# A graph layer's first dense pass in three parts along the receivers, each with its own threshold of link additions

## The chip, the cores and the metric

One core of one Trainium2 chip. The metric is the device time of one execution in microseconds; lower is better. Five engines run side by side (TensorE, VectorE, ScalarE, GpSimd, SyncE) and meet at semaphores.

## The reference, cut to what matters

Four layers on 3125 nodes of 256 features with 50000 edges, sorted by `dst`: a relational graph layer, a mixture of 8 experts (2 chosen), a second graph layer, a second mixture. The change touches the second graph layer and the order in which its edges are counted:

```python
row, col = (edge_index[0], edge_index[1])      # row = src, col = dst
deg = jax.ops.segment_sum(ones, row, num_segments=n)
denom = jnp.maximum(deg, 1.0)[:, None]
neigh_sum = jax.ops.segment_sum(X[col], row, num_segments=n)
neigh_mean = neigh_sum / denom
H = jax.nn.relu(X @ W_root + neigh_mean @ W_neigh + b)
diffs = jnp.abs(H[row] - H[col]) ** P          # P = 2
gg = jax.ops.segment_sum(diffs, row, num_segments=n) / denom
return jnp.tanh(gg)
```

## The kernel before

Nodes lie in 25 tiles of 128 (`T`, `P`). The second graph layer is computed with a dense matrix of link counts in DRAM, `links`, 25 x 128 x 25 x 128 floats: one block of 1.6 MB for each tile of `row` nodes, and in it, for each of 128 lanes, 25 columns of 128 (`A_ROW` = 3200 floats), one column for each tile of `col` nodes. Below, "senders" are the `col` side, over which a matmul contracts, and the change's "along receivers" splits those 25 columns.

*Filling `links`.* The 50176 edge places (50000 edges and padding) are held as 128 lanes x 392 columns (`C`). Edge e is at lane e // 392, column e % 392, so every column holds edges of all `dst` tiles. One addition (`add_links`, L499) is an indirect DMA of GpSimd that adds 128 numbers, one column of edges, into `links`. Four columns (`U`) are one batch, and a batch waits until all additions of the batches before have landed (L497). 98 batches in all: `ADDS_EARLY` = 9 ahead of the first expert stage, then, in each of its 56 slots (`slots(0)`, L528 to L535), one batch, or two in every third slot, 74 together; the last 15 follow the slots. In a slot GpSimd issues in this order: the gather of tokens four slots ahead (L512, after a wait for TensorE's transpose), the batch or two, the scatter of the results of two slots ago (L518, after a wait for `y_out`).

*After the slots.* SyncE loads the results back (`load_results`, L412), VectorE combines them into `x`, normalises (`layer_norm(3)`), and `root_parts` computes X @ W_root and X @ W_neigh tile by tile; the latter is split in three bf16 parts (`parts`, L334 to L340; a `first_part`, `second_part` by ScalarE, remainder and `third_part` by VectorE).

*First dense pass.* SyncE waits for all 392 additions (L435), then loads one 1.6 MB block for each tile (L448) into one of two buffers `links_f`; ScalarE turns it to fp16 (`turn_links`, L713); TensorE (`dense(n)`, n < 25, L933) runs 75 matmuls a tile, 25 columns x 3 parts of 256 or 257 numbers, into one PSUM bank; VectorE (`h_tiles`, L1352 on) takes degree, reciprocal, fused multiply-add and relu, and the result H is split again in three parts (L720, L692, L1334, L1340).

*Second dense pass.* After `square_parts`/`square_tiles` (H squared in three parts) the 25 blocks are loaded, turned and multiplied again (L935, 512 columns wide), and VectorE and ScalarE form the differences and the tanh (`diff_tiles`, `tanh_parts`). Between its matmuls TensorE transposes and routes finished tiles (`turn_unit`, `route_unit`), and ScalarE takes a square root when a group of tiles is done (`NORM_ENDS`, L734).

The names on the path: GpSimd's queue in the slots; then SyncE's wait at L435; then TensorE through both passes; then the second expert stage.

Of the kernel before, what the change touches and what calls it, by code (L numbers as in the profile page):

```python
# [21 lines left out]
P = 128  # L22
# [40 lines left out]
NORM_ENDS = (5, 10, 15, 20, 24, T)  # L63
ADDS_EARLY = 9
# [7 lines left out]
assert CODED + LAG <= KS and all(c % U == 0 for c in CODE_PARTS + LINK_PARTS) and LINK_PARTS[1] + LAG <= LATE * 2 * GB  # L72
assert T % TG == 0 and C % U == 0 and CG % U == 0 and CODED >= C and NP < 1 << BITS and A_SIZE + U * P < 1 << 24
# [3 lines left out]
def program(nc, a, out):  # L77
# [7 lines left out]
    with ExitStack() as ctx:  # L85
# [68 lines left out]
        deg = sb("deg", [P, 2, T])  # L154

# [74 lines left out]
        links_f = at(o, 2, A_ROW)  # L230
        links_h = at(o + 2 * A_ROW, 2, A_ROW, dt=F16)
        o += 3 * A_ROW
        w_layer1, bias1 = at(o, 2, 2 * D), at(o + 4 * D, D)
        rest = at(o + 5 * D, 2, D)
        square = at(o + 7 * D, 2, D)
# [6 lines left out]
        def sums_at(b):  # L242
# [37 lines left out]
        combined, root_mm, root_out, pre_out, h_out = map(  # L280
            sem, "combined root_mm root_out pre_out h_out".split())
# [17 lines left out]
        def perm_span(t, g):  # L299

            q, n, groups = (t - PERM_FROM) * 4 + g, CP // PB, (T - PERM_FROM) * 4
            return q * n // groups, (q + 1) * n // groups

# [32 lines left out]
        def _(sp):  # L336
# [10 lines left out]
            sp.dma_start(bit_of[:, :], a["c_bits"]).then_inc(consts_in, 16)  # L347
            sp.dma_start(dump[:, :], a["c_dump"]).then_inc(consts_in, 16)
# [86 lines left out]
            sp.wait_ge(links_added, 16 * C)  # L435
# [6 lines left out]
            for n in range(2 * T):  # L442
                if n >= 2:
                    sp.wait_ge(links_turned, n - 1)
                t = n % T
                if n > T and t - 4 in NORM_ENDS:
                    store_group(NORM_ENDS.index(t - 4))
                sp.dma_start(links_f[:, n % 2, :], links[t * A_TILE:(t + 1) * A_TILE, :].rearrange("(p c) o -> p (c o)", p=P)  # L448
                             ).then_inc(links_in[n % 2], 16)
            store_group(NORM_ENDS.index(24))  # L450
            sp.wait_ge(dense_mm, 2 * T)
            for k in range(2):
                for name, w in (("e1w1", e1w1), ("e1w2", e1w2)):
                    sp.dma_start(w[:, k, :].rearrange("p (e h) -> p e h", e=X),
                                 a[name][:, k * P:(k + 1) * P, :].rearrange("e c h -> c e h")).then_inc(e1_in, 16)
                sp.dma_start(e1b[:, k, :], a[f"e1b{k + 1}"].to_broadcast([P, X * D])).then_inc(e1_in, 16)
            store_group(len(NORM_ENDS) - 1)
# [316 lines left out]
        def _(pe):  # L774
# [286 lines left out]
            for n in range(2 * T):  # L1061
                dense(n)
# [583 lines left out]
```

## Time and profile before

| what | value |
| --- | --- |
| median of 3 runs | 2694.82 us (2691.73 to 2695.54) |
| the profiled execution | 2694.86 us, its span 2693.0 us |
| TensorE, VectorE, ScalarE, GpSimd busy | 78%, 37%, 34%, 51% |
| first expert slots | about 912 to 1649 us |
| end of the additions | 1789 us |
| first dense pass | 1798 to 2005 us |
| second dense pass | 2010 to 2453 us |

Times in the rows count from the start of the span. Busy shares are means over stages with different limits, so each stage is read by itself: by the chain of work that ended last, and by the timeline of the engine that the others wait for.

### The profile page before, as it was taken

To read this page: it belongs to the slowest core of one execution; us is meant where nothing else is said; L and a number is where in the kernel's file an instruction comes from. 1 tells how busy PE (TensorE), PEld (TensorE's weight loads), DVE (VectorE), ACT (ScalarE), POOL (GpSimd) and SP (SyncE) were. 2 spreads that over 40 slices of the span, in tenths; PEclk is the share of its full clock that TensorE was granted. 3 is DMA by queue.
4 is the path that set the end of the run, shared out by engine and by line. 5 is a ranking of instruction groups with operands and counts; after the bars stand their busy time and mean duration, and the time that the engine had idled before them with its cause. 6 is when DMAs were issued, how large, how long until landed. Compare 5 with 4: busy or idle time off the path is not lost.

```text
span 2693.0 us, 32265 instructions
## 1 busy us (share of the span) xinstructions
PE 2100.0 (78%) x9542; PEld 1246.2 (46%) x9543; DVE 996.7 (37%) x2282; ACT 903.1 (34%) x1949; POOL 1385.8 (51%) x1151
## 2 busy tenths in 40 slices
PE   2999699999996377766766772729999999995794
PEld 1544334444335255544544551328873444442573
DVE  6999544444444511111111114502233222125334
ACT  4777366666652011111111110314443222221331
POOL 0388677777776677877777776730000000000573
PEclk9999689899995699888888986869999999997897
DMA  3563567754447322222222224145542332312235
GB/s 117 201 143 104 205 232 276 264 172 147 116 100 173 67 18 19 22 19 19 20 18 20 19 20 109 1 114 205 196 171 98 108 108 93 107 65 104 74 97 177
DMA packets 160073, 291.92 MB, mean 108 GB/s; under 512 B 75285, under 2 KB 112936, under 8 KB 149983
## 3 DMA queue, kind: packets, MB, share of 16 engines
q1 hardware_dynamic: 69215, 208.21, 22.3%
q0 software_dynamic: 90752, 82.34, 16.6%
q8 instruction: 61, 1.00, 0.1%
q14 instruction: 45, 0.37, 0.1%
HBM read 200.26 MB, written 92.08 MB: 109 GB/s over the span
## 4 chain that ended last, share of the span: by engine, by line
PE 44%; POOL 25%; DVE 10%; DMA 9%; issue 8%; ACT 2%; SPq 2%; DVEq 0%; POOLq 0%; ACTq 0%
POOL links L499 19%; PE ps L935 14%; PE ps L933 8%; PE ps L882 6%; DMA arena<-rel_table,gidx 5%; PE ps L896 3%; PE ps L894 3%; DVE arena L1201 2%; DMA links<-shared,perm_pos 2%; PE ps L970 2%; PE ps L988 2%; POOL results L518 2%; POOL arena L487 2%; PE ps L838 2%; POOL hn L512 2%
## 5 line engine op out<-in xcount | busy, mean ns | idle before, releaser
L499 POOL DMA_INDIRECT links<-shared,perm_pos x392 | 619.7, 1581 | 198.1 <-issue 105.7
L512 POOL DMA_INDIRECT hn<-hn_table,tok_rows x112 | 110.4, 986 | 757.4 <-DVEq L1475 714.8
L487 POOL DMA_INDIRECT arena<-rel_table,gidx x416 | 405.2, 974 | 136.1 <-issue 76.8
L935 PE MATMUL ps<-arena 128*128 128x512 bf16 x1875 | 422.2, 382 | 12.0 <-DVE arena L1340 10.6
L637 ACT ACTIVATE ps<-ps,code_of 128x512 f32<-128x512 f32 x400 | 264.7, 662 | 201.5 <-PE ps L896 201.5
L882 PE MATMUL ps<-arena 128*128 128x256 f32 x832 | 283.1, 427 | 51.2 <-DMA arena<-rel_table,gidx 34.4
L984 PE MATMUL ps<-arena,hn 114*128 x560 | 171.8, 466 | 175.1 <-DVE hn L1524 169.0
L965 PE MATMUL ps<-arena,hn 128*128 x896 | 273.4, 458 | 29.2 <-issue 28.3
L935 PEld LDWEIGHTS ps<-arena 128*128 128x128 f16 x1875 | 180.2, 98 | 235.1 <-DVE arena L1340 21.2
L1304 DVE TENSOR_TENSOR hn<-hn,ps 128x256 f32 x416 | 175.2, 421 | 279.3 <-PE ps L882 178.7
L933 PE MATMUL ps<-arena 128*128 128x257 bf16 x1875 | 206.8, 273 | 57.9 <-ACT arena L713 57.9
L984 PEld LDWEIGHTS ps<-arena,hn 114*128 114x128 f32 x560 | 129.0, 236 | 217.3 <-issue 191.4
L965 PEld LDWEIGHTS ps<-arena,hn 128*128 128x128 f32 x896 | 166.2, 190 | 119.6 <-issue 43.9
L1531 DVE COPY hn<-ps 128x256 f32<-128x256 f32 x56 | 23.8, 425 | 532.8 <-DMA results<-hn,tok_rows 523.1
L933 PEld LDWEIGHTS ps<-arena 128*128 128x128 f16 x1875 | 182.7, 97 | 82.4 <-issue 58.7
L650 ACT COPY hn<-ps 128x256 f32<-128x256 f32 x112 | 41.7, 373 | 493.2 <-PE ps L955 493.2
L882 PEld LDWEIGHTS ps<-arena 128*128 128x128 f32 x832 | 164.3, 209 | 91.7 <-DMA arena<-rel_table,gidx 58.3
L477 POOL DMA_INDIRECT sorted_edges<-load,place x112 | 135.6, 1211 | 133.6 <-DVE place L1181 99.8
L896 PE MATMUL ps<-dedupe_h 128*128 128x512 f16 x400 | 164.6, 411 | 0.0
L894 PE MATMUL ps<-arena 32*128 32x512 f16 x400 | 162.4, 406 | 0.5 <-ACT ps L637 0.5
L713 ACT CAST arena<-arena 128x3200 f16<-128x3200 f32 x50 | 142.4, 2848 | 54.5 <-DMA arena<-links 54.5
L518 POOL DMA_INDIRECT results<-hn,tok_rows x112 | 113.9, 1017 | 46.2 <-issue 35.0
(230 smaller groups left out, 2465.8 us busy)
## 6 DMA issues: line engine op xcount, KB each, us to landing
arena<-links SPq DMA_DIRECT2D x50, 1600.0 KB, 6.6
links<-arena SPq DMA_DIRECT2D x25, 1600.0 KB, 6.6
rel_table<-arena SPq DMA_DIRECT2D x25, 1024.0 KB, 4.1
arena<-in_w SPq DMA_DIRECT2D x32, 341.0 KB, 4.4
arena<-results SPq DMA_DIRECT2D x16, 640.0 KB, 8.4
arena<-rel_table,gidx POOLq DMA_INDIRECT x416, 2.9
links<-shared,perm_pos POOLq DMA_INDIRECT x392, 3.0
hn_table<-hn SPq DMA_DIRECT2D x9, 640.0 KB, 3.9
```

The source lines that it names most:

```text
L487: pool.indirect_dma_start(gath[k % (2 * GB)], None, rel_table[:, :], bass.IndirectOffsetOnAxis(ap=gidx[:, k:k + 1], axis=0),).then_inc(gat ...
L499: pool.indirect_dma_start(links[:, :], bass.IndirectOffsetOnAxis(ap=link_i[:, k:k + 1], axis=0), shared[:, k:k + 1], None, compute_op=ALU.add,
L518: pool.indirect_dma_start(results[:, :], bass.IndirectOffsetOnAxis(ap=tok_rows[:, k + XB + 2, 1:2], axis=0), ys[:, k % 2, :], None, bounds ...
L637: act.activation(same, same, ACT.Relu, bias=code_of[:, 2:3], accum_out=shared[:, k:k + 1]).then_inc(same_in, 1)
L882: pe.matmul(sums_at(b), hot[:, b, :], gath[b], start=True, stop=True).then_inc(summed, 1)
L894: pe.matmul(to, codes[group, c * P:(c + 1) * P], codes[group, (c - u) * P:(c - u + U) * P], start=True, stop=False)
L896: pe.matmul(to, ident_h, before_h[:, (U - 1 - u) * P:(2 * U - 1 - u) * P], start=False, stop=True).then_inc(same_mm, 1)
L933: last = pe.matmul(ps[:, n % 2, 0:w], lhsT, parts[:, 0, part, c, 0:w], start=start, stop=stop)
L935: last = pe.matmul(ps[:, n % 2, :], lhsT, parts[:, :, part, c, 0:D], start=start, stop=stop)
L965: last = pe.matmul(ps[:, 2 * w + b, 0:HH], xsT[:, j, c, :], w13[:, 2 * w + c, bass.ds(e * H0 + b * HH, HH)], start=(c == 0), stop=(c == 1))
L984: last = pe.matmul(ps[:, 4, 0:D], hidT[0:n, j, c, :], w2[c][0:n, bass.ds(e * D, D)], start=(c == 0), stop=(c == NHC - 1))
L1304: dve.tensor_tensor(to, to, sums_at(b).unsqueeze(1), ALU.add).then_inc(added, 1)
```

## The change

Edges are laid down columns: edge e is at lane e % 128, column e // 128. Since `dst` is sorted, a column now holds 128 neighbouring edges, and the columns fill `links` in the order of its 25 sender columns. The first pass goes over these 25 columns in three parts (`CHUNKS`): 0 to 15, 16 to 21, 22 to 24, each for all 25 tiles. The loads are pieces of at most 13 columns. Part one's sums are copied to SBUF (`sums`), part two's added there, part three's added in `h_tiles`. VectorE computes (`columns_needed`, `route(0)`) after which addition all edges of part one, and of part two, are in, and SyncE reads these two numbers and waits for them; part three waits for all 392. In the slots each slot has one batch, so 33 batches follow them. The relu moves to ScalarE, the H parts run two tiles deep, the second pass loads and turns halves of 13 and 12 columns, and ScalarE copies a router unit ahead of the turn. At the end the last group of normalised rows is stored ahead of the bias loads.

```diff
+CHUNKS = ((0, 8, 16), (16, 22), (22, T))
+HALVES = (0, 13, T)
+PIECE = 13
...
-            sp.wait_ge(links_added, 16 * C)
+            def links_needed(j):
+                if j == len(CHUNKS) - 1:
+                    sp.wait_ge(links_added, 16 * C)
+                else:
+                    sp.wait_ge(links_added, sp.value_load(needs[0:1, j:j + 1], min_val=16 * U, max_val=16 * C))
...
+            sp.wait_ge(needs_out, 1)
+            for i, (n, c0, c1) in enumerate(pieces()):
+                if c0 == HALVES[0] and i >= PASS2 and n - 4 in NORM_ENDS:
+                    store_group(NORM_ENDS.index(n - 4))
+                for j in range(len(CHUNKS)):
+                    if i == first_piece(j * T):
+                        links_needed(j)
+                if i >= 2:
+                    sp.wait_ge(links_turned, i - 1)
+                sp.dma_start(links_f[:, i % 2, 0:(c1 - c0) * P],
+                             links[n * A_TILE:(n + 1) * A_TILE, :].rearrange("(p c) o -> p (c o)", p=P)[:, c0 * P:c1 * P]
+                             ).then_inc(links_in[i % 2], 16)
...
                     if l == 0:
-                        for _ in range(2 if k % 3 == 2 else 1):
-                            add_links(batch)
-                            batch += 1
+                        add_links(batch)
+                        batch += 1
...
             def h_parts():
-                turn_links(0)
+                last = first_piece(FIRSTS - T)
+                for i in range(last + 1):
+                    turn_links(i)
                 for t in range(T):
-                    turn_links(t + 1)
+                    turn_links(last + t + 1)
+                    act.wait_ge(h_raw, t + 1)
+                    act.activation(hn[:, t, :], hn[:, t, :], ACT.Relu).then_inc(h_out, 1)
                     act.wait_ge(h_out, t + 1)
                     act.copy(parts[:, 1, 0, t, 0:D], hn[:, t, :]).then_inc(first_part, 1)
-                    second(1, t, 1)
+                    if t:
+                        second(1, t - 1, 1)
+                second(1, T - 1, 1)
...
             def square_parts():
-                act.wait_ge(dense_mm, T)
+                turn_links(PASS2 + 1)
+                act.wait_ge(dense_mm, PASS2)
...
-                    if t + 1 < T:
-                        turn_links(T + t + 1)
-                    for u, _, _ in router_units(t):
-                        turn_unit(u)
+                    for half, (c0, c1) in enumerate(zip(HALVES, HALVES[1:])):
+                        for u, turn_c, _ in router_units(t):
+                            if c0 <= turn_c < c1:
+                                turn_unit(u)
+                        if t + 1 < T:
+                            turn_links(PASS2 + 2 * (t + 1) + half)
...
+            def first_dense(s):
+
+                if s >= 4:
+                    pe.wait_ge(pre_out, s - 3)
+                i, ends = first_piece(s), CHUNKS[s // T]
+                for c0, c1 in zip(ends, ends[1:]):
+                    pe.wait_ge(links_turned, i + 1)
+                    for c in range(c0, c1):
+                        for j, part in enumerate(range(NPART) if c < ends[-1] - 1 else (1, 2, 0)):
+                            w = D + 1 if part == 0 else D
+                            last = pe.matmul(ps[:, s % 4, 0:w], links_h[:, i % 2, (c - c0) * P:(c - c0 + 1) * P],
+                                             parts[:, 0, part, c, 0:w], start=(c == ends[0] and j == 0),
+                                             stop=(c == ends[-1] - 1 and j == NPART - 1))
+                    last.then_inc(dense_mm, 1)
+                    i += 1
...
+            pe.wait_ge(same_in, CODED)
+            for j in range(2):
+                last = pe.transpose(ps[0:1, 5, (j + 1) * P:(j + 2) * P], need_part[:, j:j + 1], ident)
+            last.then_inc(needs_mm, 1)
...
+            def columns_needed():
+
+                of = place[:, :].bitcast(F32)
+                for j in range(2):
+                    then(dve.scalar_tensor_tensor(of, bucket[:, 0, :], float(CHUNKS[j][-1]), col_need, ALU.is_lt, ALU.mult))
+                    ins = dve.tensor_reduce(need_part[:, j:j + 1], of, AX_X, ALU.max)
+                    if j:
+                        ins.then_inc(needs_part, 1)
+                    else:
+                        then(ins)
...
+            def chunk_sums(j):
+                for n in range(T):
+                    s = j * T + n
+                    dve.wait_ge(dense_mm, first_piece(s + 1))
+                    part = ps[:, s % 4, 0:D + 1]
+                    if j == 0:
+                        dve.tensor_copy(sums[:, n, :], part).then_inc(pre_out, 1)
+                    else:
+                        dve.wait_ge(pre_out, s - T + 1)
+                        dve.tensor_tensor(sums[:, n, :], sums[:, n, :], part, ALU.add).then_inc(pre_out, 1)
...
             def h_tiles():
+                for t in range(T + 2):
+                    if t < T:
+                        s, least = FIRSTS - T + t, deg[:, 1, t:t + 1]
+                        dve.wait_ge(dense_mm, first_piece(s + 1))
+                        dve.wait_ge(pre_out, s - T + 1)
+                        dve.tensor_tensor(sums[:, t, :], sums[:, t, :], ps[:, s % 4, 0:D + 1], ALU.add).then_inc(pre_out, 1)
+                        dve.wait_ge(pre_out, s + 1)
+                        then(dve.tensor_scalar(least, sums[:, t, D:D + 1], 1.0, None, ALU.max))
+                        then(dve.reciprocal(least, least))
+                        dve.scalar_tensor_tensor(hn[:, t, :], sums[:, t, 0:D], least, hn[:, t, :], ALU.mult, ALU.add
+                                                 ).then_inc(h_raw, 1)
+                    if 1 <= t <= T:
+                        rest_of_first(1, t - 1, hn[:, t - 1, :])
+                    if t >= 2:
+                        third(1, t - 2)
...
-        return v.reshape(P, C)
+        return np.ascontiguousarray(v.reshape(C, P).T)
```

## Rows read from the trace of the kernel before

**Rows 1.** The page, the chain that ended last, shares by engine and line.

```profile
PE 44%; POOL 25%; DVE 10%; DMA 9%; issue 8%; ACT 2%; SPq 2%; DVEq 0%; POOLq 0%; ACTq 0%
...
POOL links L499 19%; PE ps L935 14%; PE ps L933 8%; PE ps L882 6%; DMA arena<-rel_table,gidx 5%; PE ps L896 3%; PE ps L894 3%; DVE arena L1201 2%; DMA links<-shared,perm_pos 2%; PE ps L970 2%; PE ps L988 2%; POOL results L518 2%; POOL arena L487 2%; PE ps L838 2%; POOL hn L512 2%
```

**Rows 2.** The chain in order of time: start us, us, what.

```profile
1750.62 3.08 DMA links<-shared,perm_pos
...
1759.51 3.03 DMA links<-shared,perm_pos
...
1785.93 3.00 DMA links<-shared,perm_pos
...
1788.95 6.59 DMA arena<-links
...
1795.56 2.87 ACT arena L713
```

**Rows 3.** Timeline, end of the root stage: start, us, engine, line, operation.

```profile
1741.81 0.75 DVE L1340 TENSOR_TENSOR arena<-arena 128x256 bf16<-128x256 f32 x2
```

**Rows 4.** Busy time of L933 in the first pass; clock, DMA share last.

```profile
1798.40:2005.40 207.00, 206.76 (x1875) 182.73 (x1875) 0.99 0.56 202
```

**Rows 5.** Timeline of GpSimd in the slots.

```profile
1051.51 1.03 POOL L518 DMA_INDIRECT results<-hn,tok_rows  x1 [0.30 <-issue]
...
1054.15 1.60 POOL L499 DMA_INDIRECT links<-shared,perm_pos  x1 [0.30 <-issue]
...
1061.64 1.03 POOL L518 DMA_INDIRECT results<-hn,tok_rows  x1 [0.30 <-issue]
...
1080.46 1.03 POOL L518 DMA_INDIRECT results<-hn,tok_rows  x1 [0.30 <-issue]
```

**Rows 6.** Timeline of TensorE in the slots.

```profile
1593.31 4.00 PE L984 MATMUL ps<-arena,hn 114*128 x10 [10.37 <-DVE hn L1524]
...
1598.86 4.85 PE L965 MATMUL ps<-arena,hn 128*128 x16 [0.25 <-issue]
...
1607.43 4.85 PE L965 MATMUL ps<-arena,hn 128*128 x16 [0.25 <-issue]
```

**Rows 7.** Timeline of GpSimd behind the slots.

```profile
1649.00 1.56 POOL L499 DMA_INDIRECT links<-shared,perm_pos  x1 [0.30 <-issue]
...
1673.35 1.54 POOL L499 DMA_INDIRECT links<-shared,perm_pos  x1 [4.73 <-DMA links<-shared,perm_pos]
```

**Rows 8.** L499 from 1649 to 1690 us.

```profile
DMA to landing us min/median/max: 2.9/3.9/6.6
```

**Rows 9.** All engines, a window of the result loads; clock, DMA share last.

```profile
1649.00:1676.00 27.00, 0.00 (x0) 0.00 (x0) 19.72 (x49) 0.00 (x0) 15.20 (x10) 0.50 0.88 262
```

**Rows 10.** The page, DMA issues: KB each, us to landing.

```profile
arena<-links SPq DMA_DIRECT2D x50, 1600.0 KB, 6.6
...
hn_table<-hn SPq DMA_DIRECT2D x9, 640.0 KB, 3.9
```

**Rows 11.** Timeline of one H tile.

```profile
1947.89 0.16 DVE L1356 COPY deg<-ps 128x1 f32<-128x1 f32 x1 [5.03 <-PE ps L933]
...
1949.31 0.41 ACT L720 CAST arena<-hn 128x256 bf16<-128x256 f32 x1 [4.15 <-DVE hn L1362]
...
1950.64 0.42 DVE L1340 TENSOR_TENSOR arena<-arena 128x256 bf16<-128x256 f32 x1 [0.47 <-ACT arena L692]
```

**Rows 12.** All engines from 840 to 912 us.

```profile
840.00:912.00 72.00, 36.75 (x204) 34.80 (x204) 47.06 (x127) 11.19 (x28) 46.20 (x28) 0.50 0.40 76
```

**Rows 13.** Timeline of the second pass, tile 10.

```profile
2193.41 2.84 ACT L713 CAST arena<-arena 128x3200 f16<-128x3200 f32 x1
...
2196.67 0.58 PE L861 MATMUL ps<-rw,hT 128*128 128x8 f32 x4 [2.27 <-ACT hT L740]
```

**Rows 14.** Timeline of VectorE ahead of the edge sums.

```profile
277.58 0.59 DVE L1276 SCALAR_TENSOR_TENSOR lists<-ps,gloc 128x416 int32<-128x416 f32 x1
```

**Rows 15.** Timeline of GpSimd, start of the slots.

```profile
912.36 1.01 POOL L512 DMA_INDIRECT hn<-hn_table,tok_rows  x1 [3.42 <-DVEq L1475]
```

More of the change, by code:

```diff
@@ L72 @@
 assert CODED + LAG <= KS and all(c % U == 0 for c in CODE_PARTS + LINK_PARTS) and LINK_PARTS[1] + LAG <= LATE * 2 * GB
+assert all(b - a <= PIECE for ends in (*CHUNKS, HALVES) for a, b in zip(ends, ends[1:]))
 assert T % TG == 0 and C % U == 0 and CG % U == 0 and CODED >= C and NP < 1 << BITS and A_SIZE + U * P < 1 << 24
@@ L302, in perm_span, with pieces, first_piece @@
             return q * n // groups, (q + 1) * n // groups
+        def pieces():
+            return [(n, *span) for ends in (*CHUNKS, HALVES) for n in range(T) for span in zip(ends, ends[1:])]
+        def first_piece(s):
+            counts = [len(ends) - 1 for ends in (*CHUNKS, HALVES)]
+            return sum(counts[s2 // T] for s2 in range(s))
+        FIRSTS = len(CHUNKS) * T
+        PASS2 = first_piece(FIRSTS)
         def router_units(t):
@@ L440, in store_group @@
                              ).then_inc(hn_stored[1], 16)
[L442 to L449, printed above, removed]
+            sp.wait_ge(needs_out, 1)
[10 more added lines that the diff above has]
+                             ).then_inc(links_in[i % 2], 16)
             store_group(NORM_ENDS.index(24))
-            sp.wait_ge(dense_mm, 2 * T)
+            sp.wait_ge(dense_mm, len(pieces()))
             for k in range(2):
@@ L774, in _ @@
         def _(pe):
[L775 removed]
+            pe.wait_ge(consts_in, 160)
             pe.wait_ge(set_pool, 1)
@@ L926, in dense @@
                                 route_unit(u)
-                    order = range(NPART) if n >= T or c < T - 1 else (1, 2, 0)
-                    for i, part in enumerate(order):
-                        start, stop = c == 0 and i == 0, c == T - 1 and i == NPART - 1
-                        lhsT = links_h[:, n % 2, c * P:(c + 1) * P]
-                        if n < T:
-                            w = D + 1 if part == 0 else D
-                            last = pe.matmul(ps[:, n % 2, 0:w], lhsT, parts[:, 0, part, c, 0:w], start=start, stop=stop)
-                        else:
-                            last = pe.matmul(ps[:, n % 2, :], lhsT, parts[:, :, part, c, 0:D], start=start, stop=stop)
-                last.then_inc(dense_mm, 1)
+                        for part in range(NPART):
+                            last = pe.matmul(ps[:, n % 2, :], links_h[:, i % 2, (c - c0) * P:(c - c0 + 1) * P],
+                                             parts[:, :, part, c, 0:D], start=(c == 0 and part == 0),
+                                             stop=(c == T - 1 and part == NPART - 1))
+                    last.then_inc(dense_mm, 1)
+                    i += 1
             def place_tokens(l):
@@ L1060, in _ @@
             pe.wait_ge(third_part, T)
-            for n in range(2 * T):
-                dense(n)
+            for s in range(FIRSTS):
+                first_dense(s)
+            for n in range(T):
+                second_dense(n)
             turn_unit(T - 1)
@@ L1568, in _ @@
             dve.memset(zeros, 0.0).then_inc(zeros_set, 1)
+            columns_needed()
             edge_sums()
@@ L1578, in _ @@
             root_parts()
+            for j in range(len(CHUNKS) - 1):
+                chunk_sums(j)
             h_tiles()
```

85 lines of the change are left out of this document (43 added, 42 removed).

## The prediction, made before the changed kernel was timed

> **What bounds the kernel now.** I read the chain of work that ended last first, then the same chain in order of time, then GpSimd's timeline through the expert stage, and then the stages on each side. The chain's shares name TensorE, but a quarter of the span is GpSimd, nearly all of it the additions into `links` at L499 [rows 1]. In order of time the link is bare: the last addition is issued at 1785.9 us, lands at 1788.95, the first tile of `links` lands 6.6 us later, ScalarE turns it in 2.9 us, and only then does the first dense pass start [rows 2]. Everything else that this pass needs is ready at 1742.6, when the last third part of the root stage is written [rows 3]. So the wait for all 392 additions costs 56 us there, and the pass is then 1875 matmuls in 206.8 us at the full clock of 2.4 GHz [rows 4].
>
> The additions cost a second time, in the slots of the first experts. A slot of one batch (one gather of tokens, four additions, one scatter of results) takes GpSimd 10.1 us; a slot of two batches takes 18.8 us [rows 5]. The difference, 8.7 us, is four issues of 1.85 us and 1.3 us more of waiting for the landing of the batch before. TensorE's slot is 8.6 us, from one first matmul of the hidden layer to the next [rows 6], so GpSimd sets the pace in both kinds; after a double slot TensorE has stood still for 10.4 us [rows 6].
>
> **The slots (removed here, added behind).** 18 of the 56 slots lose their second batch: 18 x 8.7 = 157 us. What is behind them and depends on them (results back, combine, layer norm, root stage) moves forward by 157: the root stage ends at 1585.6, the tail of additions starts at 1649.0 - 157 = 1492.0. Can a row of single slots hold 10.1? The two singles between doubles do, and TensorE's 8.6 leaves 1.5 us. At half clock (1.2 GHz) a slot would cost 17 us, but it would then run without a break, and the stretch in which it does so was granted 0.99 [rows 4].
>
> **The additions' end.** 33 batches instead of 15 follow the slots. In the quiet stretch one takes 8.9 us (four issues, then a landing of 3.0) [rows 2]. The old kernel has issued two of its tail by 1673.35 [rows 7] and then one every 8.9, so (1742.6 - 1673.35) / 8.9 = 8 more and 10 in all by the end of the root stage; 23 are left at 1585.6; alone they would end at 1585.6 + 23 x 8.9 = 1790, as before. The work is conserved; it only no longer holds the dense pass. But now the loads of the pass run beside them. With the result loads beside them, at a DMA share of 0.88, landings reach 6.6 us and two batches take 12.2 each [rows 7 to 9]. The dense loads take 0.56 [rows 4]. Bounds for a batch: 8.9 and 12.2. I take 2.0 us extra of the possible 3.3, in proportion to 0.56 / 0.88, for the 18 batches that fall beside loads: additions end at 1790 + 36 = 1826.
>
> The Trainium skill, in "DMA: Bandwidth & Descriptors", section "SWDGE vs HWDGE vs iDMA", says that each DMA engine takes turns between the queues fed by GpSimd and by the hardware path. The longer landings beside the result loads agree; by a strict turn for every packet the extra would go to the upper end and the sum to 2572 + 18 x 1.3 = 2595.
>
> **Part one and two of the pass.** They need 64 and 88 batches (receiver sums over edges sorted by sender tile: 32664 edges lie below tile 16 and 44993 below tile 22, 128 to a column). 9 + 55 = 64 are issued before the last slot ends, so part one starts when the root stage ends. A matmul takes 206.8 / 1875 = 0.110 us. Part one: 25 x 48 x 0.110 = 132 us. Its pieces are 512 KB. From 640 KB in 3.9 us and 1600 KB in 6.6 us [rows 10] a load is 2.1 + 2.8 us per 1000 KB: 3.5 us for 512, 3.2 for 384, 2.6 for 192. A turn, from 0.41 us for 256 columns and 2.85 for 3200 [rows 2, 11], is 1.04, 0.83 and 0.5 us. Two buffers let a load start when the piece two before it is turned, so two pieces cost 3.5 + 1.04 + 0.1 = 4.65 us, less than the 5.3 of their matmuls. With additions beside it I allow 4 us in all: 136. Part two: 25 x 18 x 0.110 = 50 us, but the loop is (3.2 + 0.4 + 0.83 + 0.1) / 2 = 2.27 a tile: 57 us. Together they end at 1585.6 + 193 = 1779, before 1826. Batch 88 is done at about 1585.6 + 13 x 10.9 = 1727, as part two begins. VectorE's copies and additions (0.42 a tile) lie beside the matmuls. So parts one and two have 47 us of cover; past that they cost.
>
> **Part three with the H tiles.** Now nothing hides VectorE. Its tile was 3.2 us in a row (L1356 to L1340) [rows 11]. The new one has an addition 0.46, two small ones of 0.19, the fused one 0.52, remainder and third part at 0.35 to 0.45 each when they need not wait (the order now runs two tiles deep): 2.0 to 2.2 us. ScalarE has turn, relu, cast, second part: 0.5 + 3 x 0.41 = 1.7 and gaps. TensorE has 9 matmuls, 1.0 us, 2.0 at half clock; in the stretch after the edge sums, where it stops and starts in the same way, it was granted 0.50 [rows 12], which would make a loop of about 2.6. Bounds 1.95 and 3.2 (no overlap at all); I take 2.3. The pass ends at 1826 + 2.6 + 0.5 + 1.0 + 0.2 + 24 x 2.3 = 1886 where it ended at 1798.5 + 206.8 = 2005.3 [rows 2, 4]: 119 us earlier.
>
> **Second pass.** Same matmuls, bound by TensorE. Before, the router's unit waited 2.27 us behind a 2.84 us turn of links, which came after the square root of the norm group [rows 13]; now the unit is copied first. It occurs at tiles 10, 15 and 20: 3 x 2.27 = 6.8 us off. The extra turn ahead of the squares costs about 1.5 us and the shorter turn after them gives 1.3 back: nothing. SP's half loads have whole tiles of time.
>
> **New waits.** On SP the two thresholds stand behind the result and weight loads and ahead of nothing but the loads of the pieces, so they delay only those. ScalarE has all the turns of parts one and two queued ahead of its first relu; VectorE's first H tile follows them too, so nobody else is late. TensorE waits for the last count of equal edges ahead of its two transposes; that count belongs to the edge sums just done.
>
> **Small things.** `columns_needed` puts four VectorE instructions over 392 columns (at most the 0.59 of [rows 14] each) ahead of the first one-hots: 2.2 us, at worst all on the path; the two transposes and the reduction in `route(0)` 0.6. The new order of edges changes which addresses are gathered and scattered, not a count or a shape; I take it at nothing, and price it below. The bias loads at the end are waited for by nobody until 30 us later.
>
> **Sum.** 2694.86 (the profiled execution, whose median of runs is 2694.82) - 119 - 6.8 + 2.8 = 2572 us.
>
> **Rivals.**
> 1. Additions undisturbed by the loads: the tail ends at 1790, and the pass 36 us earlier: 2536; with part three at 1.95 a tile, 2528. For it: the adds move almost no bytes. Chance 0.22.
> 2. Small pieces wait on their loads. If a piece of any size landed in the 6.6 us of a whole tile, part one were 50 x 3.9 = 194, part two 94, part three 25 x 3.6 = 90: end at about 1965, 2650 us. Part one is slowed from a landing of 4.2 us on, but its cover of 47 us must go first; what is likely of it, with additions at 12.2 and part three at 3.2, adds up to 2572 + 40 + 22 = 2634. Chance 0.13 for 2600 to 2635. The same page of the Trainium skill ("Anatomy of one DMA" and "Rules for kernel authors") gives a fixed cost of about 2 us per DMA and advises one large transfer over many small: an estimate by it is 100 more loads x 2 us = 200 us if none were hidden. The rows' intercept of 2.1 us agrees, and the two buffers hide it in the loop above.
> 3. The other sign: additions slowed by where they go. A column now holds 128 edges of about 8 senders in one tile, so its targets share 8 rows of each receiver block. If a landing takes X us more, the tail pays 33 X, the early nine 9 X - 3.4 (GpSimd idled 3.4 before the slots, [rows 15]), and each slot what exceeds its 1.5 us of slack (the last addition is issued 1.85 before the scatter at 1051.51, lands 3.0 later, and the next slot's first is issued at 1054.15 [rows 5]). The gain of 123 is gone at 98 X - 87 = 123, X = 2.15, a landing of 5.2. At 6.0 the time is 2572 + 207 = 2779. For it: nothing in the trace, whose columns spread over all tiles. Chance 0.05 for slower, 0.09 for 2635 to 2690.
> 4. It doesn't do what it says: a threshold that asks for all columns would hold part one until 1790, then 136 + 57 + 60: end at 2043, 2729 us. The counts above speak against it: 0.03.
>
> Forecast 0.45 (2550 to 2600); 0.03 is left for below 2528. The range 2530 to 2635 leaves out 0.2. A difference of 0.2% is about what can be told from none. Faster 0.92, same 0.01, slower 0.07.
>
> **What would show it.** Results scattered every 10.1 us through all slots, the last near 1491; dense matmuls beginning near 1586 while L499 goes on; additions ending near 1826, at 10 to 11 us a batch; a gap in TensorE of some 50 us before part three; H tiles 2.0 to 2.6 us apart; no 2.3 us stalls at tiles 10, 15, 20. The prediction fails if landings of additions in the quiet slots are above 4.5 us, or slots longer than 10.5.

## The result and the profile after

The changed kernel takes 2576.39 us, median of 4 runs (2572.47 to 2580.69), against 2694.55 (2691.73 to 2695.54, 4 runs) for the kernel before: a ratio of 0.9566, 95% interval 0.9551 to 0.9581. The forecast was 2572. The profiled execution took 2578.38 us with a span of 2576.6, so 116.4 us of span went away.

The page of the changed kernel: busy time by engine, then the chain that ended last by engine and by line, then two kinds of DMA issues (KB each, us to landing).

```profile
PE 2076.2 (81%) x9544; PEld 1220.2 (47%) x9545; DVE 1016.4 (39%) x2313; ACT 932.0 (36%) x2074; POOL 1387.5 (54%) x1151
...
PE 41%; POOL 24%; DVE 12%; DMA 11%; issue 8%; ACT 2%; SPq 2%; DVEq 0%; POOLq 0%; ACTq 0%
POOL links L532 19%; PE ps L984 15%; PE ps L924 6%; DMA links<-shared,perm_pos 6%; PE ps L938 4%; PE ps L936 4%; DMA arena<-rel_table,gidx 3%; DVE arena L1259 3%; PE ps L1022 2%; PE ps L1040 2%; POOL results L551 2%; POOL hn L545 2%; PE ps L880 2%; DVE arena L1256 1%; DVE arena L1262 1%
...
arena<-links SPq DMA_DIRECT2D x50, 512.0 KB, 4.4
...
arena<-links SPq DMA_DIRECT2D x25, 384.0 KB, 3.5
```

The first pass (8% of the chain of before, L933 [rows 1]; L964 now) is no longer among its costly lines, while the additions (L532, once L499) still hold 19% and their landings have gone from 2% to 6%. The chain still runs through the additions; what has changed is the work done beside them. Milestones, from the timelines of both kernels (us from the span's start):

| event | before | after | moved | forecast |
| --- | --- | --- | --- | --- |
| edge sums end | 825.4 | 830.3 | +4.9 | +2.2 |
| root stage ends | 1742.6 | 1590.8 | -151.8 | -157 |
| all additions landed | 1788.9 | 1838.3 | +49.4 | +37 (1826) |
| first pass ends | 2005.3 | 1898.1 | -107.2 | -119 |
| from there to the end of the second pass | 447.9 | 437.8 | -10.1 | -6.8 |
| from there to the end of the span | 239.8 | 240.7 | +0.9 | 0 |

**Slots.** GpSimd's timeline, where [rows 5] showed a slot of 18.8 us (one in three had two batches):

```profile
1042.46 1.03 POOL L551 DMA_INDIRECT results<-hn,tok_rows  x1 [0.30 <-issue]
...
1052.55 1.03 POOL L551 DMA_INDIRECT results<-hn,tok_rows  x1 [0.30 <-issue]
...
1062.66 1.03 POOL L551 DMA_INDIRECT results<-hn,tok_rows  x1 [0.30 <-issue]
```

Every slot takes 10.1 us; the last result is scattered at 1495.55, 152.2 us earlier than before, which is the 157 of the forecast less the 4.9 by which the stage ahead ended later.

**Part one.** The end of the root stage (the row that answers to [rows 3]) and the first matmuls of the pass:

```profile
1590.03 0.75 DVE L1409 TENSOR_TENSOR arena<-arena 128x256 bf16<-128x256 f32 x2
...
1591.31 5.42 PE L964 MATMUL ps<-arena 128*128 128x257 bf16 x48 [2.40 <-ACT arena L746]
```

The first tile's 48 matmuls follow the last third part at once, while 23 batches of additions are still to come. What the two do to each other is in three windows: parts one, two and three. Columns as in [rows 4]: window, its length, busy time of TensorE, of its weight loads, of VectorE, ScalarE and GpSimd, granted clock, DMA share, GB/s.

```profile
1591.00:1735.00 144.00, 133.13 (x1200) 115.53 (x1200) 10.64 (x25) 51.27 (x50) 80.97 (x53) 0.98 0.73 176
1735.00:1797.00 62.00, 53.06 (x450) 43.82 (x450) 10.57 (x25) 20.80 (x25) 37.11 (x24) 0.93 0.69 160
1843.00:1898.00 55.00, 34.94 (x221) 22.87 (x219) 43.86 (x141) 35.61 (x92) 0.00 (x0) 0.84 0.35 100
```

In part one TensorE is busy for 133 of 144 us at a granted clock of 0.98, nearly all of it at 2.4 GHz. So 50 small loads cost it little, but it does not run without gaps either. And the additions beside it are slower, in GpSimd's timeline and in the landings of L532 from 1590 to 1720:

```profile
1640.26 1.54 POOL L532 DMA_INDIRECT links<-shared,perm_pos  x1 [3.94 <-DMA links<-shared,perm_pos]
...
1645.81 1.55 POOL L532 DMA_INDIRECT links<-shared,perm_pos  x1 [0.30 <-issue]
...
1652.97 1.54 POOL L532 DMA_INDIRECT links<-shared,perm_pos  x1 [5.61 <-issue]
```

```profile
DMA to landing us min/median/max: 3.4/4.7/6.2
```

This batch took 12.7 us (1652.97 - 1640.26); in the slots of the same kernel the median landing is 3.0.

**The end of the additions and part three.** The chain in order of time, to compare with [rows 2]:

```profile
1820.58 2.91 DMA links<-shared,perm_pos
...
1829.31 8.96 DMA links<-shared,perm_pos
1838.28 2.92 DMA arena<-links
...
1841.87 4.03 PE ps L964 x18
```

And TensorE's timeline, where the bracket holds the idle time ahead of part three:

```profile
1841.87 4.01 PE L964 MATMUL ps<-arena 128*128 128x257 bf16 x18 [45.81 <-ACT arena L746]
```

The gap is the forecast one (some 50 us). The surprise is in the chain: the last addition lands 8.96 us after its issue, where the median in the quiet slots is 3.0. The tiles of part three, by VectorE's addition at the head of each:

```profile
1857.44 0.42 DVE L1438 TENSOR_TENSOR arena<-arena,ps 128x257 f32<-128x257 f32 x1
...
1859.64 0.42 DVE L1438 TENSOR_TENSOR arena<-arena,ps 128x257 f32<-128x257 f32 x1 [0.19 <-PE ps L964]
...
1861.71 0.42 DVE L1438 TENSOR_TENSOR arena<-arena,ps 128x257 f32<-128x257 f32 x1
...
1863.90 0.42 DVE L1438 TENSOR_TENSOR arena<-arena,ps 128x257 f32<-128x257 f32 x1 [0.20 <-PE ps L964]
```

These tiles are 2.1 to 2.2 us apart. Over all 25 the distance is 1.9 to 3.2, on average 2.26 (54.26 us from the first addition to the last, by 24), and part three takes 59.8 us.

### The profile page after: what moved, and what is told of

It reads as the page before. It is cut to its first block, busy times and chain, and to the rows that moved or that the text cites. A ratio compares the mean times of both kernels' runs of the same rounds, so it can differ in the third digit from the quotient of the medians.

```text
span 2576.6 us, 32752 instructions
## 1 busy us (share of the span) xinstructions
PE 2076.2 (81%) x9544; PEld 1220.2 (47%) x9545; DVE 1016.4 (39%) x2313; ACT 932.0 (36%) x2074; POOL 1387.5 (54%) x1151
## 4 chain that ended last, share of the span: by engine, by line
PE 41%; POOL 24%; DVE 12%; DMA 11%; issue 8%; ACT 2%; SPq 2%; DVEq 0%; POOLq 0%; ACTq 0%
POOL links L532 19%; PE ps L984 15%; PE ps L924 6%; DMA links<-shared,perm_pos 6%; PE ps L938 4%; PE ps L936 4%; DMA arena<-rel_table,gidx 3%; DVE arena L1259 3%; PE ps L1022 2%; PE ps L1040 2%; POOL results L551 2%; POOL hn L545 2%; PE ps L880 2%; DVE arena L1256 1%; DVE arena L1262 1%
## 5 line engine op out<-in xcount | busy, mean ns | idle before, releaser
L532 POOL DMA_INDIRECT links<-shared,perm_pos x392 | 621.4, 1585 | 234.0 <-DMA links<-shared,perm_pos 121.1
L984 PE MATMUL ps<-arena 128*128 128x512 bf16 x1875 | 418.8, 379 | 12.8 <-DVE arena L1409 12.7
L746 ACT CAST arena<-arena 128x1024 f16<-128x1024 f32 (+4 forms) x150 | 161.9, 1080 | 452.2 <-PE ps L984 273.4
L964 PE MATMUL ps<-arena 128*128 128x257 bf16 (+1 forms) x1875 | 222.3, 279 | 86.8 <-ACT arena L746 85.9
L964 PEld LDWEIGHTS ps<-arena 128*128 128x128 f16 x1875 | 183.1, 99 | 126.6 <-issue 69.2
L1036 PE MATMUL ps<-arena,hn 114*128 x560 | 139.0, 396 | 50.2 <-DVE hn L1612 44.2
L1036 PEld LDWEIGHTS ps<-arena,hn 114*128 114x128 f32 x560 | 105.3, 195 | 89.3 <-issue 74.7
```

What stands on the lines that cost most here:

```text
L532: pool.indirect_dma_start(links[:, :], bass.IndirectOffsetOnAxis(ap=link_i[:, k:k + 1], axis=0), shared[:, k:k + 1], None, compute_op=ALU.add,
L964: last = pe.matmul(ps[:, s % 4, 0:w], links_h[:, i % 2, (c - c0) * P:(c - c0 + 1) * P], parts[:, 0, part, c, 0:w], start=(c == ends[0] and ...
L984: last = pe.matmul(ps[:, n % 2, :], links_h[:, i % 2, (c - c0) * P:(c - c0 + 1) * P], parts[:, :, part, c, 0:D], start=(c == 0 and part == 0),
L1036: last = pe.matmul(ps[:, 4, 0:D], hidT[0:n, j, c, :], w2[c][0:n, bass.ds(e * D, D)], start=(c == 0), stop=(c == NHC - 1))
```

## The experiments

In all of them "the ratio" is to the kernel before, run on the same chip, with its 95% interval.

**One part at a time.** The first two: the slots alone, in the kernel before, and the pass alone, with the slots of before.

```diff
(kernel before)
-                        for _ in range(2 if k % 3 == 2 else 1):
-                            add_links(batch)
-                            batch += 1
+                        add_links(batch)
+                        batch += 1
```

> The kernel before with one batch in every slot and 33 batches behind the slots, and nothing else changed. My theory (additions are conserved, the dense pass waits for all of them): the root stage ends some 157 us earlier, near 1586, the last addition lands near 1789 as before, the first dense matmul stays near 1798, and the time is 2694 +- 5 us. Rival (the slots bring the gain by themselves, because TensorE no longer stops in double slots): the time falls by more than 20 us.

Measured: 2694.47 us, ratio 1.0004 (0.9995 to 1.0014). The chain:

```profile
1784.89 3.00 DMA links<-shared,perm_pos
1787.91 6.37 DMA arena<-links
```

The 157 us saved in the slots return in full behind them: the last addition is issued within 1.1 us of where it was [rows 2], and the first dense matmul starts at 1797.3. The slots have a value only if something can be done before the additions end.

```diff
(changed kernel)
-                        add_links(batch)
-                        batch += 1
+                        for _ in range(2 if k % 3 == 2 else 1):
+                            add_links(batch)
+                            batch += 1
```

> The changed kernel with the old schedule of the slots (two batches in every third slot). My theory (the parts can only use what the slots give back): the root stage ends near 1748, parts one and two then run to about 1948 and are themselves the bound, additions end near 1806 under them, and part three ends near 2006; the time is about 2684 us (2675 to 2695). Rival (the three parts bring the gain by themselves): under 2650.

Measured: 2679.20 us, ratio 0.9945 (0.9929 to 0.9962). The first and last tile of part one and of part two, and the first of part three, in VectorE's timeline:

```profile
1756.71 0.43 DVE L1428 COPY arena<-ps 128x257 f32<-128x257 f32 x1 [7.65 <-PE ps L965]
...
1891.90 0.43 DVE L1428 COPY arena<-ps 128x257 f32<-128x257 f32 x1 [4.83 <-PE ps L965]
1893.87 0.42 DVE L1431 TENSOR_TENSOR arena<-arena,ps 128x257 f32<-128x257 f32 x1 [1.54 <-PE ps L965]
...
1944.77 0.42 DVE L1431 TENSOR_TENSOR arena<-arena,ps 128x257 f32<-128x257 f32 x1 [1.66 <-PE ps L965]
1945.76 0.42 DVE L1439 TENSOR_TENSOR arena<-arena,ps 128x257 f32<-128x257 f32 x1 [0.56 <-PE ps L965]
```

The additions' last issue is at 1801.8, long before the parts are through, so these run back to back at their own speed: part three ends at 1997, 8 us before the old pass did. The two halves of the change are worth 0 and 14 us (2693.28 of before, run beside it, less 2679.20) alone, and 118 together. But not all of the 14 is the parts' doing. The profiled execution is 15.8 us shorter than that of before: 8.2 at the end of the first pass, 9.6 in the second pass (438.3 us for 447.9), less 2.0 behind it. The 9.6 come from the router unit ahead of the turn, which gives as much without any parts (below).

**The thresholds.** The same kernel, with every part waiting for all 392 additions:

```diff
(changed kernel)
-                if j == len(CHUNKS) - 1:
+                if j >= 0:
                     sp.wait_ge(links_added, 16 * C)
```

> The changed kernel, but all three parts wait for all 392 additions. My theory (loads of the pieces slow the additions): with no loads beside them the additions end near 1801 instead of 1838, that is 8.9 us a batch and one last landing of 9; then parts one and two take 190 and part three 60, and the time is 2730 us (2715 to 2745). Rival (the additions are slow in the changed kernel for another reason, such as their targets): they end near 1838 here too, and the time is near 2770.

Measured: 2728.54 us, ratio 1.0137 (1.0120 to 1.0154). Its last addition, and the windows of parts one and two (columns as above):

```profile
1787.94 8.34 DMA links<-shared,perm_pos
```

```profile
1802.00:1936.00 134.00, 133.93 (x1205) 117.69 (x1206) 10.55 (x25) 52.32 (x51) 0.00 (x0) 0.98 0.64 195
1936.00:1989.00 53.00, 50.26 (x450) 42.60 (x449) 10.34 (x26) 20.20 (x25) 0.00 (x0) 1.00 0.62 180
```

This is rival 4 built (2729 in the prediction): three parts without their thresholds lose 35 us against the 2693.28 of before run beside it. It also gives both prices of contention, because additions and loads no longer overlap. With no loads beside them the additions end at 1796.3, against 1838.3: 42 us, of which 3.7 lie before them (the edge sums end at 826.6, not 830.3), so the loads cost the additions 38 us here. In three further kernels below with one batch in every slot and all 392 additions (constant thresholds, spread padding targets, H tiles one by one) the same reckoning, from last issue to last issue, gives 33.4, 33.9 and 34.5 us, so the price is 33 to 38. And with no additions beside it, TensorE is busy for 133.93 of 134 us in part one and the two parts take 187 us, against 206: the additions cost the pass 19 us, which lie in the cover. The loads of 512 KB land after 3.5 us in this kernel, for 4.4 in the changed one:

```profile
arena<-links SPq DMA_DIRECT2D x50, 512.0 KB, 3.5
```

**The order of edges.** In the kernel before, edges down columns and nothing else:

```diff
(kernel before)
-        return v.reshape(P, C)
+        return np.ascontiguousarray(v.reshape(C, P).T)
```

> The kernel before with only the edges laid down columns. The last column is then 128 padding places, whose targets are 128 neighbouring floats. Theory (neighbouring targets are slow, other things equal): the last landing is 9 us instead of 3, landings in the quiet slots stay at 3.0, and something of the 5 us by which the gather stage of the changed kernel ends later is seen; 2699 to 2706 us. Rival 1 (new order of edges costs nothing and the long last landing comes from the loads): last landing 3.0, 2694. Rival 2 (locality slows every addition): landings of 4 us or more in the slots, over 2750.

Measured: 2701.57 us, ratio 1.0029 (1.0019 to 1.0039). The chain at the end of the additions:

```profile
1787.18 8.32 DMA links<-shared,perm_pos
1795.51 7.63 DMA arena<-links
```

The order of edges alone costs 8 us (against the 2693.28 of before run beside it): 5.3 in this one landing (8.32 for 3.00), and 2.7 before it, for the edge sums end at 828.1 and not at 825.4. Landings in the quiet slots stay at 3.0, so rival 3, additions slowed throughout, does not happen; the long landing is that of the last column. That column, 391, is only padding, and padding goes to places behind `links` that stand side by side: 128 targets in 512 bytes. Two kernels test that.

```diff
(changed kernel, column 391 left out: it adds only padding)
-                for k in range(batch * U, (batch + 1) * U):
+                for k in range(batch * U, min((batch + 1) * U, C - 1)):
...
-                    sp.wait_ge(links_added, 16 * C)
+                    sp.wait_ge(links_added, 16 * (C - 1))
```

> The changed kernel without the addition of the last column, whose 128 places are all padding (result unchanged), and part three waiting for 391. Theory (that column's 9 us landing is on the path): the additions end some 6 us plus one issue earlier, near 1831, and the time is 2568 to 2571 us. Rival (the landing of the last addition is long whichever it is, because the queue drains): the landing of column 390, now the last, is 8 to 9 us too and less than 3 us are gained.

```diff
(changed kernel, padding targets 32 floats apart)
-        "c_dump": (A_SIZE + np.arange(U)[None, :] * P + i[:, None]).astype(np.float32),
+        "c_dump": (A_SIZE + 32 * (np.arange(U)[None, :] * P + i[:, None])).astype(np.float32),
```

The stretch behind `links` that is allotted and zeroed grows with it. Repeated links, which add nothing of their own, go to the same places as padding.

> The changed kernel with all 392 additions, but the places that padding and duplicates add to are 32 floats apart instead of side by side. Theory (128 targets in one 512-byte stretch are added one after another): the last landing falls from 9 to 3 to 4 us and the time by 5 to 6, to about 2571. Rival (an addition of padding is slow wherever it goes): landing 9, time 2576.

Measured, in this order: 2571.36 us, ratio 0.9552 (0.9538 to 0.9565), and 2565.88 us, ratio 0.9525 (0.9508 to 0.9542). The last addition of the kernel that leaves the column out, and then of the one that spreads the targets:

```profile
1821.48 5.67 DMA links<-shared,perm_pos
```

```profile
1824.26 2.94 DMA links<-shared,perm_pos
1827.21 2.34 DMA arena<-links
```

With column 391 gone the kernel's interval still overlaps that of the changed kernel (0.9551 to 0.9581), so here the landing is the evidence and not the time. The last column is now 390, which holds 80 edges and 48 padding places: 5.67 us, between the two. With the same 392 additions and the targets apart the landing is 2.94. So the cause is the neighbourhood of the targets, not the column's being last, nor the number of additions. The second kernel gained 10.3 us on the kernel with constant thresholds (2576.15, below, run beside it), 4 to 5 more than its landing explains; its runs spread over 12 us (2558.93 to 2570.83), and that remainder was not traced. Both together:

> The changed kernel with both edits on padding: the last column's addition left out (all padding, result unchanged) and the places that padding adds to 32 floats apart. Theory: each alone takes the slow landing off the end, together they save that once and one issue of 1.85 us: last landing 3.0, 2562 to 2565 us, against 2576.4 of the changed kernel.

Measured: 2567.94 us, ratio 0.9527 (0.9514 to 0.9540). A miss: leaving the column out gives nothing that can be told from none once the targets are apart (landing 2.94 again, issued at 1824.73; the intervals overlap). The 1.85 us of one issue less is within what the end of the additions varies by from one profile to the next (last issue at 1829.3, 1824.3 and 1823.1 in the changed kernel, the one with constant thresholds and the one with H tiles one by one, whose additions are the same).

**The computed thresholds.** Numbers 64 and 88 written in, `columns_needed`, its transposes, its reduction and SyncE's wait for it left out:

```diff
(changed kernel)
-                    sp.wait_ge(links_added, sp.value_load(needs[0:1, j:j + 1], min_val=16 * U, max_val=16 * C))
+                    sp.wait_ge(links_added, 16 * U * (64, 88)[j])
...
-            sp.wait_ge(needs_out, 1)
...
-            columns_needed()
             edge_sums()
```

> The changed kernel with the two thresholds written in as constants (64 and 88 batches, which are these inputs' values) and without the work that computes them. My step gave that work 2.8 us, all on the path: 2573 to 2574. Rival (it costs the whole 5 us by which the edge sums end later): 2571. Rival (it lies beside the first gathers): 2576, no difference.

Measured: 2576.15 us, ratio 0.9571 (0.9557 to 0.9584); the edge sums end at 829.6. The ratios of this and the changed kernel differ by 0.0005, with 0.0015 of interval on each side, so the work on the thresholds costs nothing measurable; 2.8 us could hide in those intervals, but the edge sums end only 0.7 us earlier, so the 4.9 us before the slots are not its doing. The trace of the changed kernel shows why: the first gather is issued at 287.08 and `columns_needed` runs from 287.68 to 289.97, behind it and beside the gathers.

**The unit ahead of the turn.** In the kernel before, a router unit is copied before the turn up to tile 20:

```diff
(kernel before)
+                    if t < T - 4:
+                        for u, _, _ in router_units(t):
+                            turn_unit(u)
                     if t + 1 < T:
                         turn_links(T + t + 1)
-                    for u, _, _ in router_units(t):
-                        turn_unit(u)
+                    if t >= T - 4:
+                        for u, _, _ in router_units(t):
+                            turn_unit(u)
```

> The kernel before with one edit: in the second pass ScalarE copies the router unit ahead of the turn of links (tiles up to 20). My step gave 3 x 2.27 = 6.8 us; the second pass of the changed kernel is 10.1 us shorter. Theory (the stall also drops the granted clock for some us behind it, which the stall's own length leaves out): 10 to 12 us, 2682 to 2684. Rival (the stall's length is all): 6.8, 2687.

Measured: 2683.58 us, ratio 0.9964 (0.9951 to 0.9978), 9.6 us less than the 2693.13 of before run beside it. Around tile 10, first this kernel, then the kernel before (columns as above):

```profile
2190.00:2215.00 25.00, 25.00 (x123) 11.84 (x122) 7.71 (x22) 8.15 (x7) 0.00 (x0) 1.00 0.42 144
```

```profile
2190.00:2215.00 25.00, 22.73 (x102) 10.02 (x101) 8.96 (x26) 8.96 (x8) 0.00 (x0) 0.93 0.22 76
```

And 2 us a little behind each of the three stalls of the kernel before, which end at 2196.67 [rows 13], 2284.74 and 2372.82:

```profile
2198.00:2200.00 2.00, 2.00 (x6) 0.69 (x5) 0.00 (x0) 0.00 (x0) 0.00 (x0) 0.50 0.87 333
...
2286.00:2288.00 2.00, 2.00 (x6) 0.76 (x5) 0.00 (x0) 0.00 (x0) 0.00 (x0) 0.51 0.87 333
...
2374.00:2376.00 2.00, 2.00 (x11) 0.86 (x9) 0.00 (x0) 0.00 (x0) 0.00 (x0) 1.00 0.77 307
```

All three stalls are 2.3 us long. Behind the first two the granted clock was at its level of 1.2 GHz (0.50, 0.51) for some us, with 6 matmuls in 2 us for 11; behind the third it stayed at 2.4 GHz (1.00). By VectorE's timeline the first two tiles took 4.2 us more than their neighbours and the third 2.5. So a stall can cost more than its length, and here did in two of three cases: the stretch of this pass from tile 1 on takes 402.85 us against 413.73, 10.9 for three stalls.

**H tiles one by one.** The second part (ScalarE), the remainder and the third part (VectorE) of a tile directly behind its own relu, in the order of before, but with the relu still on ScalarE:

```diff
(changed kernel)
-                    if t:
-                        second(1, t - 1, 1)
-                second(1, T - 1, 1)
+                    second(1, t, 1)
...
-                    if 1 <= t <= T:
-                        rest_of_first(1, t - 1, hn[:, t - 1, :])
-                    if t >= 2:
-                        third(1, t - 2)
+                    dve.wait_ge(h_out, t + 1)
+                    rest_of_first(1, t, hn[:, t, :])
+                    third(1, t)
```

> The changed kernel with the H tiles of part three in the order of before: remainder and third part of a tile directly behind its H, nothing of the next tile in between. My step said that part three is set by VectorE and ScalarE, 2.3 us a tile in the new order, and at most 3.2 without overlap; with the relu now a trip to ScalarE the chain of a tile adds up to 0.46 + 0.19 + 0.19 + 0.52 + 0.5 + 0.45 + 0.45 + 0.5 + 0.45 = 3.7 us. Theory: 3.5 to 3.9 us a tile, part three 90 to 98 us instead of 60, time 2607 to 2615. Rival (part three is set by its loads or by TensorE at half clock, and the order matters little): under 2590.

Measured: 2605.74 us, ratio 0.9678 (0.9663 to 0.9692). The additions at the head of its tiles:

```profile
1872.54 0.42 DVE L1436 TENSOR_TENSOR arena<-arena,ps 128x257 f32<-128x257 f32 x1
...
1876.08 0.42 DVE L1436 TENSOR_TENSOR arena<-arena,ps 128x257 f32<-128x257 f32 x1
...
1879.62 0.42 DVE L1436 TENSOR_TENSOR arena<-arena,ps 128x257 f32<-128x257 f32 x1
```

3.54 us a tile for 2.26 on average: that is inside the expected 3.5 to 3.9, and the time 1 us below the expected range. With the relu on ScalarE, running two tiles deep is worth 29 us.

**The gap of 46 us.** Can TensorE's idle time before part three be used? The kernel with both edits on padding is given a second batch in 4 of the 56 slots, so that the gap shrinks:

```diff
(changed kernel, column 391 left out, padding targets 32 floats apart)
-                        add_links(batch)
-                        batch += 1
+                        for _ in range(2 if k % 14 == 13 else 1):
+                            add_links(batch)
+                            batch += 1
```

> As the one before, with a second batch in four of the 56 slots (29 behind the slots instead of 33). TensorE stands still for about 40 us before part three; this puts 35 us of additions ahead of part one. Theory (additions are conserved and a batch pays for running beside loads wherever it is): parts one and two end 35 us later, the additions end at the same time to 3 us, and the time is the same to 4 us. Rival (fewer batches beside loads, less paid): 8 us or more gained.

Measured: 2567.53 us, ratio 0.9529 (0.9516 to 0.9542), against 2567.94 for the same kernel without. The idle time of the first pass's matmuls, with the four batches and without:

```profile
L965 PE MATMUL ps<-arena 128*128 128x257 bf16 (+1 forms) x1875 | 218.6, 276 | 44.8 <-ACT arena L747 42.7 <-DVE arena L1428 1.1
```

```profile
L964 PE MATMUL ps<-arena 128*128 128x257 bf16 (+1 forms) x1875 | 223.7, 281 | 79.5 <-ACT arena L746 79.1
```

TensorE idles 35 us less in this pass and the kernel is no faster: the last addition is issued at 1826.4 instead of 1824.7, and only that counts. Parts one and two end 25 us later and not the expected 35 (last addition of part two at 1817.5 for 1792.3): they start 39.5 us later (1626.0 for 1586.5) but run 14 us faster, with fewer batches beside them. Moving four batches from behind the slots into them changes nothing at the queue's end.

The lowest median is that of the changed kernel with its padding targets apart: 2565.88 us; its interval (0.9508 to 0.9542) lies below that of the changed kernel (0.9551 to 0.9581), and below that of the kernel with constant thresholds (0.9557 to 0.9584). The two kernels with both edits on padding (0.9527, 0.9529) can't be told from it.

## Why the prediction was right, and where it was not

The forecast, 2572 (2530 to 2635), was 4 us below the measured 2576, and the mechanism is as it was told; but some terms of the sum missed. That they cancel down to 4 us is luck: the largest, the end of the additions, is off by 12.

- **Slots: right.** 157 us off the slots at 10.1 us each, and, as the kernel with single slots alone shows, nothing off the additions' end.
- **The additions' end: right in its main term, wrong in one that was not there.** The contention was put at 36 us and measures 38 (33 to 38 over four kernels). The end was 1838.3 and not 1826: 4.9 us from the stage ahead, 6.0 from the last landing (8.96 for 3.0), and 1.4 from contention and rounding. The rival of undisturbed additions (2536) falls: their median landing beside the loads is 4.7 us. The Trainium skill's rule that an engine takes turns between the queues ("DMA: Bandwidth & Descriptors", section "SWDGE vs HWDGE vs iDMA") fits slower landings on both sides, but its reading as a strict turn for every packet, 59 us (36 + 18 x 1.3), does not: 33 to 38 were measured.
- **Edge order at nothing: the step that failed.** It was priced only as a slowdown of every addition (rival 3), and there the quiet landings of 3.0 refute it. What it does is 5 to 6 us at the one addition whose 128 targets are neighbours, and some 3 to 4 us before the slots. Ten kernels with the new order end their edge sums at 825.7 to 830.3 (mean 828.4), and three with the old order at 824.2 to 825.4 (mean 824.6). The traces place this loss ahead of the first gather of edge rows: it is issued at 280.1 to 280.5 with the old order and at 283.3 to 287.1 with the new, while from there to the end of the edge sums the old order takes 543.7 to 545.3 us and the new 542.3 to 544.7. Before, and with the order of edges alone changed:

```profile
280.09 0.99 POOL L487 DMA_INDIRECT arena<-rel_table,gidx  x1 [9.28 <-DVE gloc L1281]
```

```profile
284.92 0.98 POOL L487 DMA_INDIRECT arena<-rel_table,gidx  x1 [11.84 <-DVE gloc L1281]
```

So the gathers are not slower; the loss lies in what runs ahead of them, where the edges are sorted. Which step of it pays was not tried and stays open.
- **Small things at 2.8 us: not there.** With constants for thresholds the edge sums end 0.7 us earlier and the time can't be told apart; VectorE's extra work lies beside the gathers.
- **Parts one and two: 193 forecast, 206 measured,** with landings of 4.4 us for 512 KB where 3.5 was taken, and a granted clock of 0.93 in part two. They ended at 1797, 41 us before the additions; as the prediction said, this error costs nothing while that cover stands. The cause is the additions beside them: without these the two parts take 187 and the 512 KB land after the 3.5 us taken. The Trainium skill advises few large transfers ("DMA: Bandwidth & Descriptors", section "Rules for kernel authors"); the estimate of 200 us with nothing hidden did not come: by the row of the kernel that waits for all, TensorE is busy for 133.9 of 134 us in part one, so the two buffers hide the small loads there, and with additions beside them 133.1 of 144. Rival 2 falls with it.
- **Part three: right.** 59.8 us against 59.5 (2.6 + 0.5 + 1.0 + 0.2 + 24 x 2.3), at 2.26 us a tile for 2.3. TensorE was granted 0.84 in it, where 0.50 was feared.
- **The pass as a whole: -107 for -119,** the difference being that of the additions' end.
- **Second pass: -10.1 for -6.8.** The three stalls were found and their cause was right; they were worth 10.9, because only their length was counted and not the lower clock behind two of them. The extra turn ahead of the squares, put at nothing, is nearly that: the second pass's first matmul comes 2.1 us later behind the last one of the first pass (7.4 for 5.3), and its first tile is 1.3 us shorter.

The errors add up: 11.8 at the pass's end and 0.9 behind the second pass, less 3.3 in the second pass and 2.8 for small things, are 6.6 us, by which the profiled execution (2578.38) lies above 2572; the median lies 4.4 above it.

## What to carry to other kernels

When a stage waits for the end of a long queue, cut it by what each part of it needs, and only then move the queue's items out of the way of others: here the parts with their thresholds were worth 14 us alone (some 8 of them at the pass's end), moving the items 0, and both together 118. The work in the queue was conserved here, so the end of the queue plus what must follow it (the last 60 us) is the new bound, and the 35 us of idle time taken from TensorE before that end were worth nothing. And look at where filler goes: one column of padding cost 5 to 6 us at the very end of the queue. At last, measure a change of layout by itself: the order of edges was put at nothing and cost 8 us.

## What the runs showed of the hardware

- An indirect accumulating DMA of 128 single floats lands after 2.9 to 3.0 us when its targets lie apart, after 8.3 to 9.0 when all 128 lie in 512 neighbouring bytes, and after 5.7 when 48 of them do; with the same targets 128 bytes apart it is 2.94 again.
- In a stretch with a DMA share of 0.73, beside loads, the same additions land after 4.7 us (median) for 3.0. Loads of 512 KB land after 4.4 us with additions beside them and after 3.5 without, and the stage took 206 and 187 us.
- 128 targets of about 8 senders in one tile of `links` (the new order) land no later than 128 targets spread over all tiles: 3.0 us, the median in the quiet slots of both.
- Of three stalls of TensorE of 2.3 us, each in a stretch granted 1.00, two were followed by some us at 0.50 and cost 4.2 us each, and one was not and cost 2.5.
